# Third layer's weighted spreadings: ScalarE makes three of a chunk's sixteen one-hots, VectorE thirteen

**Profiler page.** How to read it: one execution, slowest core, us unless ns; L and a number is a source line. 1 busy time by engine, 2 the same in 40 slices (tenths; PEclk the granted TensorE clock), 3 DMA queues, 4 the chain that set the end, 5 groups by cost and what they waited for, 6 DMA issues and landing times. The chain is left out here.

```text
span 16057.4 us, 573279 instructions
## 1 busy us (share of the span) xinstructions
PE 10852.2 (68%) x194105; PEld 8878.3 (55%) x194106; DVE 11962.9 (75%) x25681; ACT 7555.9 (47%) x21377; POOL 8311.1 (52%) x7384
## 2 busy tenths in 40 slices
PE   5666666667620378867777577966866696686678
PEld 4555555555510367745556455755755574575567
DVE  9766666666655477789997898899886586577566
ACT  0111111211122266844456455855765585576567
POOL 0577777777767666013330286068228607814840
PEclk8777777777755699988888899989985695597579
DMA  8334333333357597979989575966777697687767
GB/s 342 109 123 125 121 124 125 120 124 123 122 158 185 156 393 294 346 269 340 334 292 293 201 253 179 353 234 225 263 262 260 204 344 239 210 313 261 258 227 266
DMA packets 1669516, 3681.24 MB, mean 229 GB/s; under 512 B 311680, under 2 KB 600286, under 8 KB 1668564
## 3 DMA queue, kind: packets, MB, share of 16 engines
q1 hardware_dynamic: 1260980, 2643.13, 50.8%
q0 software_dynamic: 408208, 1033.94, 16.7%
q10 hardware_dynamic: 144, 1.60, 0.0%
HBM read 2509.52 MB, written 1610.99 MB: 257 GB/s over the span
## 5 line engine op out<-in xcount | busy, mean ns | idle before, releaser
L1518 POOL DMA_INDIRECT messages<-exp_stage,exp_block_rows x3036 | 3959.9, 1304 | 3875.3 <-ACT exp_stage L1498 1601.9
L897 POOL DMA_INDIRECT records<-rec,row_i x3125 | 3121.0, 999 | 1446.2 <-issue 825.3
L1375 PE MATMUL exp_rows<-tab,h 128*128 x13344 | 1634.1, 302 | 983.0 <-ACT exp_stage L1498 787.7
L1369 PE MATMUL exp_rows<-tab,h 128*128 x40032 | 1754.6, 195 | 673.4 <-DVE h L1415 336.9
L1369 PEld LDWEIGHTS exp_rows<-tab,h 128*128 128x128 bf16 x40032 | 1526.5, 100 | 1008.0 <-issue 870.3
L1375 PEld LDWEIGHTS exp_rows<-tab,h 128*128 128x128 bf16 x13344 | 1291.8, 130 | 1325.1 <-issue 1298.0
L1695 PEld LDWEIGHTS sum_sums<-sum_slots,sum_onehot 128*128 128x128 bf16 (+1 forms) x53232 | 1423.2, 96 | 375.4 <-issue 346.7
L1695 PE MATMUL sum_sums<-sum_slots,sum_onehot 128*128 128x48 bf16 (+2 forms) x53232 | 1505.4, 184 | 136.8 <-DVE sum_onehot L1623 55.6
L720 ACT COPY rec<-emeta 128x40 f32 (+1 forms) x625 | 140.2, 224 | 3059.1 <-DMA records<-rec,row_i 3059.1
L841 PE MATMUL ps_l<-place_high,turned 98*128 98x98 f16 x3125 | 499.0, 256 | 1236.3 <-DVE place_low L775 1234.8
L1498 ACT CAST exp_stage<-exp_rows 128x576 bf16<-128x576 f32 x2277 | 1303.5, 645 | 41.5 <-PE exp_rows L1375 40.4
(11 more groups left out here) (344 smaller groups left out, 25741.0 us busy)
## 6 DMA issues: line engine op xcount, KB each, us to landing
sum_slots<-messages SPq DMA_DIRECT2D x1662, 576.0 KB, 5.6
slots<-src_places_as_bytes SPq DMA_DIRECT2D x759, 256.0 KB
sum_slots<-messages SPq DMA_DIRECT2D x253, 600.0 KB, 5.6
messages<-zeros SPq DMA_DIRECT2D x124, 1149.0 KB
l_places<-dst_places SPq DMA_DIRECT2D x277, 512.0 KB, 6.2
exp_places<-src_places SPq DMA_DIRECT2D x253, 512.0 KB
exp_places<-src_places_as_bytes SPq DMA_DIRECT2D x506, 256.0 KB
recc<-records SPq DMA_DIRECT2D x277, 448.0 KB
```

Source lines behind the costliest of these rows:

```text
L897: pool.indirect_dma_start(rec_dram, bass.IndirectOffsetOnAxis(ap=row_i[:, g, k:k + 1], axis=0), rec[:, g, k, :], None).then_inc(put[g], 16)
L1369: last = pe.matmul(rows_at(u, a, k), of, flat[:, bass.ds(w * (3 * width) + j * width, width)], start=j + q == 0, stop=end and j == 2)
L1375: last = pe.matmul(got[:, u % NW, k // 2, at:at + 3 * D], of, flat[:, bass.ds(w * (3 * D), 3 * D)], start=q == 0, stop=end)
L1518: pool.indirect_dma_start(lines, bass.IndirectOffsetOnAxis(ap=row_d[:, c, g:g + 1], axis=0), stage[:, c, g, :], None, element_offset=0 if ...
```

**Old kernel.**

- time, median of 3 runs: 16127.72 us (16072.02 to 16136.34)
- the profiled execution, its own time: 16059.18 us
- its span in the profile: 16057.4 us
- VectorE busy: 11962.9 us (75%)
- TensorE busy: 10852.2 us (68%)
- GpSimd busy: 8311.1 us (52%)
- ScalarE busy: 7555.9 us (47%)

**Reference program.**

```python
def spmm(edge_index, edge_weight, x, n):
    src, dst = (edge_index[0], edge_index[1])
    msgs = x[src] * edge_weight[:, None]
    return jax.ops.segment_sum(msgs, dst, num_segments=n)
scale = 1.0 / 3
avg = features * scale
x = features
for _ in range(2):
    x = spmm(edge_index, edge_weight, x, n)
    avg = avg + x * scale
```

**Change tried.** In the two weighted spreadings of the third layer VectorE compares the first thirteen of a chunk's sixteen one-hots. ScalarE makes the last three with two instructions, a chunk ahead: the distance |place - number of the partition| into `away`, then relu(1 - distance) into a buffer of its own (`late_oh`, in the mixed area `late_apart`). It issues the first behind the terms of a chunk's first unit and the second behind those of its second. TensorE waits for them ahead of a chunk's second unit. SyncE waits for both engines before it loads a places buffer again. So that ScalarE knows the area of the next chunk, its loop over turns is written out as five parts in place of three, in every spreading.

```diff
+                late = LATE if weighted and not extra else 0      # LATE = 3
+                    less_col = scoped(s, f"exp_less_col{e}", [P, 1], F32)
+                    away = scoped(s, f"exp_away{e}", [P, late * P], BF16)
+                    late_oh = scoped(s, f"exp_late{e}", [P, RS, late, P], BF16)
+                    late_apart = scoped(s, f"exp_late_apart{e}", [P, RS, late, 3, H], BF16)
...
                                     lone_wait(sp, x_oh, i * RC + (bc + c + 1 - RP))
+                                    if late:
+                                        lone_wait(sp, x_off, i * RC + (bl + c + 1 - RP))
...
+                                    if late and n == UC - 1:
+                                        lone_wait(pe, x_late, i * RC + (bl + c + 1))
...
-                                dve.tensor_scalar(onehot[:, c % RS, :, :].rearrange("p n e -> p (n e)"),
-                                                  places[:, c % RP, :], pcol1[:, :], None,
+                                dve.tensor_scalar(onehot[:, c % RS, 0:CS - late, :].rearrange("p n e -> p (n e)"),
+                                                  places[:, c % RP, 0:(CS - late) * P], pcol1[:, :], None,
                                                   ALU.is_equal).then_inc(x_oh, 1)
...
+                        def distances(i, first, c, mixed):
+                            act.wait_ge(x_ld[c % RP], (i * per_turn + (ba[c % RP] + c // RP + 1)) * 16)
+                            if c or not first:
+                                act.wait_ge(x_late, i * RC + (bl + c))
+                            act.activation(away[:, :], places[:, c % RP, (CS - late) * P:CS * P], ACT.Abs,
+                                           bias=less_col[:, :], scale=1.0).then_inc(x_off, 1)
+
+                        def late_onehots(i, first, c, mixed):
+                            act.wait_ge(x_off, i * RC + (bl + c + 1))
+                            if c >= RS or not first:
+                                act.wait_ge(x_mm, i * UT + (bu + (c + 1 - RS) * UC))
...
+                            act.activation(to, of, ACT.Relu,
+                                           bias=one_col[:, :], scale=-1.0).then_inc(x_late, 1)
...
                                             second_term(i - 1, *before(u, 2))
+                                        if late:
+                                            for_next((distances, late_onehots)[n], i, first, c, many, mixed, then_mixed)
...
-                        turns_and_rest(act, TURNS_S, REST_S, turn)
+                        turn(0, True, RC, False, False)
+                        with act.Fori(1, SINGLE - 1) as i:
+                            turn(i, False, RC, False, False)
+                        turn(SINGLE - 1, False, RC, False, True)
+                        with act.Fori(SINGLE, TURNS_S) as i:
+                            turn(i, False, RC, True, True)
+                        if REST_S:
+                            turn(TURNS_S, False, REST_S, True, True)
```

More of the change, by code:

```diff
@@ L1235, in gnn_kernel @@
         x_row = sem("exp_block_rows")
+        x_off, x_late, x_near = sem("exp_distances"), sem("exp_late_onehots"), sem("exp_less_col")
+        LATE = 3
+        n_late, n_near = [0], [0]
         n_exp, n_unit, n_out, n_weighted = [0], [0], [0], [0]
@@ L1275, in expand @@
                     places = scoped(s, f"exp_places{e}", [P, RP, CH * B * P], BF16 if extra else U8)
+                late = LATE if weighted and not extra else 0
+                bl = n_late[0]
+                if late:
+                    assert REST_S
+                    n_late[0] += CHUNKS_S
+                    n_near[0] += 2
+                    less_col = scoped(s, f"exp_less_col{e}", [P, 1], F32)
+                    away = scoped(s, f"exp_away{e}", [P, late * P], BF16)
+                    late_oh = scoped(s, f"exp_late{e}", [P, RS, late, P], BF16)
+                    late_apart = scoped(s, f"exp_late_apart{e}", [P, RS, late, 3, H], BF16)
                 onehot = h1_flat[:, 0:RS * CS * P // 2].bitcast(BF16).rearrange("p (q n e) -> p q n e", q=RS, e=P)
@@ L1359, in turn @@
                                             n_of = half * BH + k
-                                            if mixed:
+                                            late_of = n_of - (CS - late)
+                                            if late_of >= 0 and mixed:
+                                                products = [(late_apart[:, c % RS, late_of, q:q + 2, :].rearrange(
+                                                    "p a e -> p (a e)"), ws[2 * (c * CH + g) + q]) for q in range(2)]
+                                            elif late_of >= 0:
+                                                products = [(late_oh[:, c % RS, late_of, :], ws[c * CH + g])]
+                                            elif mixed:
                                                 products = [(apart[:, c % RS, n_of, q:q + 2, :].rearrange(
@@ L1410, in compare @@
                             if mixed:
-                                dve.tensor_scalar(apart[:, c % RS, :, 0:3:2, :],
-                                                  places[:, c % RP, :].rearrange("p (n a e) -> p n a e", a=2, e=H),
+                                dve.tensor_scalar(apart[:, c % RS, 0:CS - late, 0:3:2, :],
+                                                  places[:, c % RP, 0:(CS - late) * P].rearrange(
+                                                      "p (n a e) -> p n a e", a=2, e=H),
                                                   pcol1[:, :], None, ALU.is_equal).then_inc(x_oh, 1)
                             else:
-                                dve.tensor_scalar(onehot[:, c % RS, :, :].rearrange("p n e -> p (n e)"),
-                                                  places[:, c % RP, :], pcol1[:, :], None,
+                                dve.tensor_scalar(onehot[:, c % RS, 0:CS - late, :].rearrange("p n e -> p (n e)"),
+                                                  places[:, c % RP, 0:(CS - late) * P], pcol1[:, :], None,
                                                   ALU.is_equal).then_inc(x_oh, 1)
@@ L1457, in turn @@
                                         dve.tensor_copy(*copy_out(dve, i - 1, False, RC - 1, n)).then_inc(x_out[1], 1)
+                        if late:
+                            dve.memset(late_apart[:, :, :, 1, :], 0.0).then_inc(x_near, 1)
+                            dve.tensor_scalar(less_col[:, :], pcol1[:, :], -1.0, None, ALU.mult).then_inc(x_near, 1)
                         turns_in_areas(dve, SINGLE, TURNS_S, REST_S, turn)
@@ L1482, in second_term, with for_next, turn @@
                             act.copy(terms(c, n, 1), left(u)).then_inc(x_second, 1)
-                        def turn(i, first, many):
+                        def distances(i, first, c, mixed):
[8 more added lines that the diff above has]
+                                act.wait_ge(x_mm, i * UT + (bu + (c + 1 - RS) * UC))
+                            if mixed:
+                                to = late_apart[:, c % RS, :, 0:3:2, :]
+                                of = away[:, :].rearrange("p (n a e) -> p n a e", a=2, e=H)
+                            else:
+                                to = late_oh[:, c % RS, :, :].rearrange("p n e -> p (n e)")
+                                of = away[:, :]
+                            act.activation(to, of, ACT.Relu,
+                                           bias=one_col[:, :], scale=-1.0).then_inc(x_late, 1)
+                        def for_next(step, i, first, c, many, mixed, then_mixed):
+                            if c + 1 < many:
+                                step(i, first, c + 1, mixed)
+                            elif many == RC:
+                                step(i + 1, False, 0, then_mixed)
+                        if late:
+                            act.wait_ge(x_near, n_near[0])
+                            distances(0, True, 0, False)
+                            late_onehots(0, True, 0, False)
+                        def turn(i, first, many, mixed, then_mixed):
                             for c in range(many):
```

**Outcome.** The edit cost 1.2% of the run time.

| | before | after |
|---|---|---|
| time, median | 16096.45 us (16062.79 to 16136.34, 10 runs) | 16264.89 us (16247.91 to 16336.5, 10 runs) |
| ratio to before | | 1.0117, 95% interval 1.0097 to 1.0138 |
| span of the profiled execution | 16057.4 us | 16262.0 us |

What follows compares the result with a forecast made beforehand. The prediction took VectorE to set the pace, at 3.37 us per chunk. From 16127.7 us it took 94 (first areas) and 3 (mixed area) and added 5 (code, waits): 16036 us, range 15970 to 16100.

Steps and rivals of the forecast that it cites:

- The step that failed: First area: ScalarE's second added instruction, near 0.48 us, lands in the idle 1.2 us while VectorE compares, off the path.
- The size of the gain: First areas: the comparison loses 384 of 2048 columns, 0.207 us per chunk; 456 x 0.207 = 94 us.
- The mixed area's small gain: Mixed area, TensorE working 43 of 50 us and VectorE 40: its 50 chunks give some 3 us.
- The prediction's way to a slower kernel: First areas: ScalarE's first added instruction makes VectorE's third terms wait 0.3 us per chunk, 137 us, 16170 us; slower: chance 0.05.
- ScalarE's added instructions: Per chunk, two instructions of 384 columns, each near 0.48 us, of which 0.38 us holds up the next.
- GpSimd's scatters: First area: the long scatter, 1.78 us, is stretched by the comparison and should shrink along with it.
- The longer code: Whole kernel: the longer code and the added waits take back 5 us.

**Why the prediction was wrong.**

It forecast 16036 us and 0.55 for a gain of over 0.5%; measured were 16264.89 us and a ratio of 1.0117 (1.0097 to 1.0138).

**The main cause.** TensorE's second unit of a chunk waits for late one-hots that ScalarE makes too late. ScalarE is "a chunk ahead" only by its own count. It takes the terms of units that VectorE weighs while it is already in the next chunk. So the late one-hots of a chunk, issued behind the terms of the chunk before, are made only when VectorE has already compared that chunk itself and then weighed both units of the one before. TensorE waits for them (230.3 us in the first area of one spreading), VectorE waits for TensorE's products, ScalarE for VectorE's weighing, and the next late one-hots for ScalarE's terms. The ring takes 3.46 us at full clock, where VectorE alone needed 3.37 before. Issuing the same two ScalarE instructions one chunk earlier turned 16265 us into 16003.48 us and made the two spreadings 72 us shorter than before; taking the wait away and leaving ScalarE's work in shortened the two spreadings by the same 72 us, where the change lengthened them by 188 us.

**The step that failed** is what the prediction said of ScalarE's second added instruction, the one that finishes the late one-hots: "the other lands in the idle 1.2 us while VectorE compares. Neither is on the path." The place was right: the instruction starts at 9303.63 beside a comparison of 9303.23 to 9304.49. But it is on the path: TensorE had stood idle for 1.52 us when it went on behind it, and over the area it waited 230.3 us for this instruction. The prediction asked whether ScalarE had the time, and not which chunk's one-hots it was making in it and who stood waiting. The lead of one chunk holds by the program's indices; the lag of ScalarE behind VectorE, which the kernel's text has (the weighing is of a unit two earlier), used that lead up.

**Where the time went (+188 us in the two spreadings).** From the first to the last comparison of the first area, 227 chunks, VectorE took 761.3 us before (9110.0 to 9871.3) and 832.5 after (9111.5 to 9944.0), 3.35 and 3.67 us per chunk; the second spreading has the same within 0.3 us. That makes 143 us in both. At a granted clock of 1.00 a chunk of the ring takes 3.46 to 3.47 us: 454 x 0.11 = 50 us. The remaining 93 us come with the clock, which was 0.75 over the area where it had been 0.92. At 0.50 (1.2 GHz) a chunk of the ring took 3.81 us, because the ring contains TensorE's unit: from its first product to its last, 1.3 us there and 1.0 at 1.00. Before, with VectorE setting the pace, a chunk took 3.37 us at either level. The mixed areas give 2 x 18 = 37 us, and the ends the remaining 8. The split between ring and clock is worked out from the records; no run held the clock fixed.

**The size of the gain was right where it could show.** Forecast were 0.207 us less per comparison and 94 us less for the first areas. The comparison's median fell from 1275 to 1078 ns, and with two chunks of lead the same stretch takes 717.7 us in place of 761.3, 87 us less in the two spreadings.

**The mixed area's small gain was wrong in sign.** The prediction had 3 us less for both. From its first to its last comparison the mixed area took 93.3 us before, 111.6 after, and 101.2 with two chunks of lead: even without the ring it is 8 us longer, and VectorE's comparison there has become longer in place of shorter, 1935 ns for 1276, as told below. With the ring the longer comparison isn't what costs: with VectorE comparing all sixteen again, in 1277 ns, the mixed area took 112.4 us. How much of the 8 us it costs without the ring no run separates.

**The prediction's way to a slower kernel had the direction and not the mechanism.** It had 16170 us, from ScalarE's first added instruction holding up VectorE's third terms by 0.3 us per chunk. Ahead of its 454 third terms VectorE waited 0.0 us. With VectorE comparing all sixteen again, 91 us of its work came back for 6 us of time, so VectorE had slack. The wait was for the second added instruction, and it was TensorE's.

**ScalarE's added instructions were sized too short**: 0.48 us forecast, 0.63 measured. The forecast took the 0.48 us of a term, which reads PSUM; these read SBUF, and unlike the terms they take a bias from a column there. The Trainium skill, "Perfetto Trace Analysis", section "Optimizing Scalar/DVE Operations", gives ScalarE a fixed cost of about 93 ns on SBUF and 51 on PSUM, and says that the profiled latency is about twice that. By that, an estimate, 0.08 us of the 0.15 us would be due to it, so the trace agrees in direction and not in size. What the source and the bias cost each, no run separates. The second of the two instructions is part of the ring's 3.46 us.

**GpSimd's scatters did shrink along with the comparison**, as forecast: the long one of a chunk from 1.78 to 1.58 us with two chunks of lead, 0.20 us like the comparison.

**The longer code cost nothing that shows**: with no late one-hots and ScalarE's loop in its new five parts, the two spreadings took 1.7 us more than before and the ratio was 0.9994 (0.9974 to 1.0015). Forecast were 5 us for the code and the added waits, which this can't tell from nothing.

**What to carry to other kernels.**

An engine that is to work "ahead" must be ahead of the engine that waits for it, not of its own place in the loop. Before work is moved to an idle engine, write down for one chunk which unit each engine is at, and follow the new semaphore round: if the waiter's product feeds, over weighing and terms, the instruction in front of the new work, there is a ring, and its length is the sum of its members, whatever share of time each is idle. Here one chunk more of lead, at no cost in work, made the difference between two spreadings 188 us longer and 72 us shorter.

**What the runs showed of the hardware.**

**Thirteen one-hots in halves took longer than sixteen.** In the mixed area the comparison writes each one-hot as two halves with a gap between. Its lines, of before and then of after (xcount, ns min/median/max, first and last start):

```profile
L1411 DVE TENSOR_SCALAR h<-exp_places,pcol x50: 1164/1276/1548, 9876.4 to 11362.8; 128x2048 bf16<-128x2048 uint8 x50
```

```profile
L1434 DVE TENSOR_SCALAR h<-exp_places,pcol x50: 1828/1935/1939, 9951.5 to 11543.6; 128x1664 bf16<-128x1664 uint8 x50
```

1935 ns for 1664 columns against 1276 for 2048, 1.16 ns a column in place of 0.62, with either lead of ScalarE; with all sixteen compared again it is 1277 ns. In the first area, where thirteen are one run, 1664 columns take 1078 ns. The Trainium skill, "VectorE: DVE Perf Modes", section "What auto-detection actually checks", says that an operation with a single source gets the double rate if source and destination are in SBUF and their outermost dimensions are both even or equal. The trace records the source as one run of 1664 and the destination as 13 x 2 x 64, before as one run of 2048 and 16 x 2 x 64. By that rule thirteen lose the rate and sixteen keep it, and the trace agrees. Twelve or fourteen pieces weren't tried.

**A slow comparison leaves GpSimd alone.** Two kinds of stretches with GpSimd's scatters, in the kernel with two chunks of lead, first area and then mixed area:

```profile
L1589 POOL DMA_INDIRECT messages<-exp_stage,exp_block_rows x445: 967/1381/1598, 9123.3 to 9828.4; - x149
```

```profile
L1589 POOL DMA_INDIRECT messages<-exp_stage,exp_block_rows x48: 971/972/975, 9839.9 to 9938.5; - x48
```

Beside the fast comparison of 1.08 us a scatter takes up to 1.6 us; beside the comparison of 1.94 us none of 48 takes over 975 ns, though one, for example, runs from 9890.80 to 9891.77 within a comparison of 9889.90 to 9891.84. The Trainium skill, "SBUF — State Buffer", section "SBUF: two separate sides", has VectorE's two-port modes and GpSimd share a pair of ports, which whichever starts first holds for its whole instruction while the other is blocked. The trace agrees that each can hold up the other. In the slow kernel the scatter of 9303.94 starts 0.71 us into the comparison of 9303.23, and both are longer than by themselves: the comparison 1.26 us in place of 1.08 (up to 1.36 in other chunks), the scatter 1.39 in place of 0.97. It doesn't agree on who goes first, taken by the recorded starts: before, the long scatter starts at 9305.20, 0.38 us ahead of the comparison of 9305.58, and yet the comparison takes its usual 1.27 us and the scatter 1.78, ending 0.13 us behind it.

**TensorE's granted clock was lower where it waited for the late one-hots.** Over the first area of the first spreading it was 0.75 and 0.76 in the two kernels that wait for them with one chunk of lead (thirteen or sixteen compared), and 0.91 to 0.93 in the others (before, two chunks of lead, no wait, code alone). In the slow kernel TensorE's waits in this area add up to 279 us of 829, before to 218 of 750, with two chunks of lead to 176 of 714; single waits of 1.9 and 2.0 us occur in these two as well. That the waits lowered the clock is inferred from these figures and wasn't tested by itself. What the lower clock costs hangs on what sets the pace: with VectorE in the lead a chunk took 3.37 us at 0.50 as at 1.00, in the ring 3.81 in place of 3.46.
